# Pairwise field interactions of a recommender tower: weights of a row group as one 128-column tile or as two of 64

**Trace summary.** How to read it: one execution, slowest core, us unless ns; L and a number is a source line. 1 busy time by engine, 2 the same in 40 slices (tenths; PEclk the granted TensorE clock), 3 DMA queues, 4 the chain that set the end, 5 groups by cost and what they waited for, 6 DMA issues and landing times.

```text
span 639.9 us, 16805 instructions
## 1 busy us (share of the span) xinstructions
PE 617.1 (96%) x7296; PEld 159.3 (25%) x7296; DVE 525.9 (82%) x496; ACT 305.4 (48%) x231; POOL 416.9 (65%) x436
## 2 busy tenths in 40 slices
PE   4769999999999999999999999999999999999998
PEld 1322222222222222222222222322222222222222
DVE  5688999999887888888888788889888888888841
ACT  6659998999835759505754457500100000000102
POOL 5777777777777777777777777777777777400000
PEclk9989999999999999999999999999999999999999
DMA  6943132203231120302040302102131301102000
GB/s 219 344 129 101 36 97 67 45 14 97 56 91 31 44 68 15 97 14 64 17 129 15 80 14 52 27 16 59 22 91 20 82 14 29 44 1 52 3 2 0
DMA packets 29721, 38.38 MB, mean 60 GB/s; under 512 B 10992, under 2 KB 18816, under 8 KB 29392
## 3 DMA queue, kind: packets, MB, share of 16 engines
q1 hardware_dynamic: 14112, 24.80, 13.3%
q0 software_dynamic: 13824, 7.11, 6.4%
q10 hardware_dynamic: 1712, 5.41, 2.2%
HBM read 21.48 MB, written 0.07 MB: 34 GB/s over the span
## 4 chain that ended last, share of the span: by engine, by line
PE 89%; ACT 4%; DMA 3%; issue 3%; DVE 1%; ACTq 0%; SPq 0%; DVEq 0%
PE t_ps L811 30%; PE z_ps L835 27%; PE x_ps L854 14%; PE x_ps L775 10%; PE x_ps L867 3%; ACT one_hot L593 3%; PE t_ps L854 2%; DMA hot_ids<-ids_half 1%; PE t_ps L867 1%; DMA hot_sb<-hot_ids 1%; ACT one_hot L596 1%; PE t_ps L775 1%; PE t_ps L759 1%; DMA prod<-idx_lay 0%; PE x_ps L879 0%
## 5 line engine op out<-in xcount | busy, mean ns | idle before, releaser
L696 DVE TENSOR_TENSOR prod<-t_ps,e_t 128x1024 f32<-128x1024 f32 x392 | 458.2, 1213 | 79.6 <-PE t_ps L811 66.6
L544 POOL DMA_INDIRECT rows<-cold_tables,idx x432 | 416.7, 965 | 136.0 <-issue 131.4
L811 PE MATMUL t_ps<-e_t,w_sb 32*64 32x512 f32 x3120 | 221.4, 613 | 0.0
L835 PE MATMUL z_ps<-prod,select 128*32 128x512 f32 x1560 | 201.9, 599 | 0.6 <-ACT z_sb L631 0.4
L593 ACT ACTIVATE one_hot<-hot_sb,row_number 128x2048 bf16<-128x2048 f16 (+1 forms) x69 | 130.0, 1884 | 17.8 <-PE x_ps L775 12.3
L596 ACT ACTIVATE one_hot<-one_hot 128x2048 bf16<-128x2048 bf16 (+1 forms) x69 | 124.2, 1799 | 2.2
L854 PE MATMUL x_ps<-z_sb,w_sb 128*32 128x512 f32 x800 | 101.3, 597 | 0.0
L775 PE MATMUL x_ps<-one_hot,tables 128*32 128x512 bf16 x1194 | 82.1, 387 | 7.2 <-DVE tables L662 4.3
L811 PEld LDWEIGHTS t_ps<-e_t,w_sb 32*64 32x64 f32 x3120 | 47.5, 129 | 147.8 <-DVE prod L696 90.2
L835 PEld LDWEIGHTS z_ps<-prod,select 128*32 128x32 f32 x1560 | 39.7, 109 | 126.6 <-DVE prod L696 55.7
L631 ACT COPY z_sb<-z_ps 128x512 f32<-128x512 f32 x28 | 16.3, 584 | 104.4 <-PE z_ps L835 87.3
(11 more groups left out here) (29 smaller groups left out, 75.1 us busy)
## 6 DMA issues: line engine op xcount, KB each, us to landing
e_t<-e_t SPq DMA_DIRECT2D x64, 128.0 KB
e_t<-e_t SPq DMA_DIRECT2D x112, 64.0 KB
rows<-cold_tables,idx POOLq DMA_INDIRECT x432
hot_sb<-hot_ids SPq DMA_DIRECT2D x11, 512.0 KB
w_sb<-w_lay ACTq DMA_DIRECT2D x1, 1792.0 KB
z_sb<-hot_tables SPq DMA_DIRECT2D x4, 320.0 KB, 5.1
w_sb<-w_lay ACTq DMA_DIRECT2D x1, 1152.0 KB, 9.8
w_sb<-w_lay ACTq DMA_DIRECT2D x1, 896.0 KB, 6.0
```

What stands on the lines that cost most here:

```text
L544: pool.indirect_dma_start(out=rows[:, slot, span, :], out_offset=None, in_=table, in_offset=bass.IndirectOffsetOnAxis(ap=idx[:, n, span:sp ...
L696: nc.vector.tensor_tensor(prod[:, u % PROD_SLOTS, 0:banks, :], t_ps[:, at:at + banks, :], by, ALU.mult).then_inc(mult_done, 1)
L811: mm = nc.tensor.matmul(t_ps[cols, at + n, :], w_sb[part, b, cols], e_t[part, e_slot(k, of[side]), :], start=True, stop=True)
L835: mm = nc.tensor.matmul(z_ps[E * q:E * q + E, :], select[:, E - PER - PER * s:2 * E - PER - PER * s], prod[:, (u + q // 2) % PROD_SLOTS, q ...
```

**Starting point.**

- time, median of 3 runs: 642.19 us (641.52 to 643.82)
- the profiled execution: its time, its span: 641.85 us, 639.9 us
- TensorE matmul busy: 617.1 us, 96%
- TensorE weight load busy: 159.3 us, 25%
- VectorE (DVE) busy: 525.9 us, 82%
- ScalarE (ACT) busy: 305.4 us, 48%
- GpSimd (POOL) busy: 416.9 us, 65%
- mean granted TensorE clock: 0.997 of full speed

**Reference program.**

```python
e = jnp.stack([tbl_0[ids[:, 0]], tbl_1[ids[:, 1]], ..., tbl_39[ids[:, 39]]], axis=1)   # (2048, 40, 32)
...
_I_IDX, _J_IDX = np.triu_indices(NUM_FIELDS, k=1)
vi = embeddings[:, _I_IDX, :]
vj = embeddings[:, _J_IDX, :]
z = jnp.einsum('bke,kef,bkf->bk', vi, W, vj)                                            # W: (780, 32, 32)
...
h = jnp.concatenate([z, dense_ctx], axis=1)
h = jnp.maximum(h @ W_top1 + b_top1, 0.0)      # 796 -> 512
h = jnp.maximum(h @ W_top2 + b_top2, 0.0)      # 512 -> 256
y = h @ W_top3                                 # 256 -> 1
```

**Change tried.** In the bursts between two groups, each row group's weights are loaded as one tile of 32 rows by 128 columns, with one matmul into the whole bank, where the kernel before has two matmuls on two tiles of 64 columns. Weights, inputs, PSUM banks, semaphores and the order of the bursts are the same. The inner bursts keep the two sides.

```diff
                     for n, (r, of) in enumerate(banks):
                         part = slice(E * r, E * r + E)
+                        if g < c:
+                            mm = nc.tensor.matmul(t_ps[:, at + n, :], w_sb[part, b, :],
+                                                  e_t[part, e_slot(k, g), :], start=True, stop=True)
+                            continue
                         for side in range(2):
                             cols = slice(P // 2 * side, P // 2 * side + P // 2)
                             mm = nc.tensor.matmul(t_ps[cols, at + n, :], w_sb[part, b, cols],
```

**After the run.** New time over old: 1.007, so slower.

The changed kernel takes 646.34 us (644.96 to 647.04), the kernel before 641.62 us (640.89 to 643.82) in the same 10 rounds: the ratio is 1.007 (95% interval 1.0058 to 1.0082), so it is 4.7 us slower. The forecast was 636 us, 6 us faster, with a range from 630 to 646. Two executions in the experiments, one of 3,358 us (four tiles of 32 columns) and one of 1,218 us (the kernel before), were disturbed and are in no ratio.

The account below looks back on a forecast made before the run. The prediction took TensorE to bound the kernel, with 180 bursts on the chain. Fewer starts at 0.03 to 0.045 us per burst gave 5.4 to 8.1 us, 6 us taken off, so 636 us, range 630 to 646.

Parts of the forecast that it names:

- half-hidden load: First weight load of a burst behind the switch: only the load counts, half hidden, and starts cost nothing; no chance given.
- TensorE sets the time, and DVE neither gains nor loses: Where the change acts: TensorE bounds the kernel; DVE, busy 82% of the span, has slack.
- The array work is equal: Bursts between groups: eight half-width tiles fill what four full-width tiles fill, each still streaming its two passes.
- The switch of tile shape stays and costs 0.14 us: Eight 128x32 instructions take 0.86 us behind their own shape and 1.00 us behind a burst; this 0.14 us stays.
- Fewer starts save 0.03 to 0.045 us per burst: Four starts in place of eight, about 7 ns each: 5.4 to 8.1 us off over 180 bursts, 6 us taken.
- The wider load: Load of 128 columns right behind the switch: about 42 ns more; if half shows, the gain is about 2 us.
- The slow end: All of the wider load shows and the stagger is worth nothing: 180 x 0.042 = 7.6 us more, 650 us.

**Why the prediction was wrong.**

**The cause of the slower kernel.** A burst stands behind work of another tile shape. There its first weight load has no running matmuls to hide under, and the load of 128 columns takes 182 ns where that of 64 takes 129. The second half of the burst's matmuls starts later by as much: 0.54 us behind the first and not 0.48, where matmuls behind their own shape have 0.43. That is 53 ns more per burst; four fewer starts in a wave give back about 28 ns. 25 ns x 180 bursts = 4.5 us, and the kernel went from 641.6 to 646.3 us (ratio 1.007, 1.0058 to 1.0082). What keeps the load from being made earlier, during the work before the switch, no run here shows.

Four variants of the bursts between groups, with the change that (load - 129) + 7 x (starts - 8) gives per burst:

| tiles per row group | first load | starts in a wave | by the sum | burst on the chain | kernel against before |
|---|---|---|---|---|---|
| 2 of 64 (before) | 129 ns | 8 | | 1.04 us | |
| 1 of 128 (the change) | 182 ns | 4 | +25 ns | 1.07 us | +4.7 us |
| 4 of 32 | 103 ns | 16 | +30 ns | 1.09 us | +7.8 us |
| 1 of 64, half the columns left out | 129 ns | 4 | -28 ns | 1.02 us | -4.2 us |
| 2 of 32, half the columns left out | 103 ns | 8 | -26 ns | 1.02 us | -4.8 us |

A start's 7 ns hold for four and eight starts; the 16 of the third line cost nearer 9 ns each, by the trace, which makes its +30 ns the measured 43. The change and the four tiles of 32, which leave nothing out, suffice against a half-hidden load. If only half of its growth counted, the change's +26 ns a burst would leave nothing for the starts, and four tiles of 32 columns would be faster than the kernel before; they were 7.8 us slower.

Point by point:

- *TensorE sets the time, and DVE neither gains nor loses.* Right. The chain is still matmuls end to end in the loop, DVE's busy time is 526.0 us against 525.9, and the loss is that of the bursts alone.
- *The array work is equal.* Right. With every burst computed twice, the burst took 0.86 us longer on the chain with either tile (1.90 us against 1.04, and 1.93 against 1.07), and the two doubled kernels lay 4.7 us apart, as the single ones do.
- *The switch of tile shape stays and costs 0.14 us.* Right; the piece behind a burst still takes 1.00 us and not 0.86. The Trainium skill, "TensorEngine Tiling (Array Packing)", section Key Properties, says that changing the tiling mode, and not just the tile, drains TensorE; the trace agrees in that the time appears only behind another shape, 1.00 us against 0.86. Some 0.02 us of the 0.14 is not the switch alone but the exposed part of a load of 32 columns: the second wave of such a reduction comes 0.45 us behind its first start, and not 0.43.
- *Fewer starts save 0.03 to 0.045 us per burst, since the 0.04 us by which a burst (1.04) is longer than a reduction behind the switch (1.00) is the stagger of its starts.* Right in kind, too large. With half the columns left out, so that four starts were left and the load stayed as it was, the kernel took 637.7 us, 4.2 us less, which is 23 ns a burst (16 to 31 by the interval). The stagger that the prediction read, 7 ns a start, gives 4 x 7 = 28 ns, below the 30 it began its range with. That burst of four starts still took 1.02 us, and the reduction, with as many starts, 1.00: the 0.02 us between them are the longer load, 129 ns and not 109, so that about half of the 0.04 us was load and not starts.
- *The wider load is no term of the sum that gives 636 us; if half of it shows, the gain is still 2 us.* This is the step that failed, in its share and its size. The prediction named the load, as the thing that stands right behind the switch with nothing to hide under, and even so put it at nothing in the likeliest sum and gave the case in which it all shows to the slow end only. All of the difference shows: with half the columns left out, eight starts kept and the load cut from 129 to 103 ns, the kernel took 636.82 us, 4.8 us less (3.7 to 5.8), against 180 x 0.026 = 4.7 us. Its size was put at 42 ns, from 109 ns for 32 columns and 129 for 64, which would give 40. But the 109 ns belong to loads of 128 rows; loads of 32 rows and 32 columns take 103. From 103, 129 and 182 ns the step is 26 or 27 ns for each 32 columns. The Trainium skill, "TensorE: Matmul & The Clock Gate", section LDWEIGHTS (loading the stationary operand), gives columns / 1.2 ns, from which an estimate for 64 more columns is 53 ns; the trace agrees, with 182 - 129 = 53 ns. For a whole load of 128 columns the same rule is 107 ns, where the trace has 182, and it makes the rows count for nothing, where the trace has 103 and 109 ns; there the measurement decides.
- *The slow end: all of the load shows and the starts are worth nothing, 650 us.* Its first half came true and its second did not. With both terms as measured the sum is +53 - 28 = +25 ns per burst.

The forecast went the other way because two terms that stood side by side in the same piece of the chain were not weighed alike: the saving was counted in full, and more, and the cost at nothing, for which no row spoke. The trace of the kernel before held a hint: the second wave of a burst started 0.48 us behind the first start, where matmuls behind work of their own shape have 0.43 us. With loads of 128 columns the 0.48 us became 0.54.

**What to carry to other kernels.**

Where matmuls stand behind a switch of tile shape, count every nanosecond by which the first weight load of the new shape grows with its columns (here 53 ns from 64 to 128), and 7 to 9 ns for each start of a wave; inside a run of one shape both vanished here under the streaming, with 0.86 us for the second set of a doubled burst at either width. Fewer and wider instructions are then no gain by themselves: here the middle of three widths that do the same work was the best. The gap between the starts of two waves, against the same gap behind work of the same shape (0.48 and 0.54 us against 0.43), tells from a trace that a load is exposed.

**What the runs showed of the hardware.**

- Of one set of weights of 32 rows by 128 columns per row group, cut into 1, 2 or 4 tiles, the cut in two was the fastest: 646.3, 641.6 and 649.6 us.
- A load of 32 columns took 103 ns with 32 rows and 109 ns with 128 rows.
- Cutting a wave into more tiles cost about 7 ns a start from four to eight starts and near 9 ns from eight to 16, seen as a later first matmul of the next shape.
- The exposed part of the load is seen as a later second wave, not as a later first matmul: the record of the first matmul starts within some 10 ns of its load's, and the mean matmul of the bursts grows in its place, 613 to 640 ns. A longer mean of a matmul group is thus no proof of slower streaming; with every burst computed twice the mean of the wide tiles fell to 613 ns, while waves behind the first one came every 0.43 us.
